# VectorE's queue in a quantised product reordered, and GpSimd's factor chains cut to their powers

## The diff under test

The statistics transposes and the broadcast of the hidden factor move by one output tile (the first later, the second earlier). The order of VectorE's work inside `after` changes: reads of the product first, then requantisation steps, spread over u = 0 to 14 instead of 0 to 7, then the attention head, whose steps come at closer points. `h_sums` of half 1 moves from u = 8 to u = 16. GpSimd keeps one power per factor chain, and VectorE does the operations before and after it. GpSimd also takes the receptance mix (`mix_r`), in two passes, with x1's second half as its scratch. `HEAD_AT` drives TensorE's side too. Semaphore counts are adapted.

```diff
     XN_AT = {(0, 3): 0, (1, 0): 1, (1, 1): 2, (1, 2): 3}
-    HEAD_AT = {2: [0], 4: [1], 6: [2], 7: [3, 4], 8: [5, 6], 106: [7], 108: [8], 110: [9], 112: [10]}
-    QUANT_AT = {u: u for u in range(8)}
+    HEAD_AT = {2: [0], 3: [1], 4: [2], 5: [3, 4], 6: [5, 6], 106: [7], 108: [8], 110: [9], 112: [10]}
+    QUANT_AT = {0: 0, 3: 1, 5: 2, 8: 3, 9: 4, 11: 5, 12: 6, 14: 7}
...
-                    if (hf, t) == (0, 1):
+                    if (hf, t) == (0, 2):
                         h_tr(c)
                     if c + 1 < NCH and (hf, t) in XN_AT:
                         xn_tr(c + 1, XN_AT[hf, t])
-                    if (hf, t) == (1, 2):
+                    if (hf, t) == (1, 1):
...
-            e.wait_ge(s_mix, 6 * c + 6)
+            e.wait_ge(s_mixr, 2 * c + 2)
             kvr(2, 0, 512)
...
+            cleared(e, ("hm", c))
+            e.tensor_scalar(hs2[:, 4:8], hs2[:, 4:8], 1e-30, None, ALU.max).then_inc(s_hm, 1)
+        def h_factor(c):
+            r, m = pl[:, 80:84], pl[:, 84:88]
+            e.wait_ge(s_hp, c + 1)
+            own(e.tensor_tensor(m, m, r, ALU.mult))
+            join()
+            own(e.tensor_scalar(m, m, 1e-5, None, ALU.max))
+            join()
+            own(e.reciprocal(pl[:, 88:92], m))
+            join()
+            e.scalar_tensor_tensor(pl[:, 40:44], pl[:, 88:92], 127.0, r, ALU.mult, ALU.mult).then_inc(s_hc, 1)
+            own(e.tensor_scalar(pl[:, 44:48], m, wcol[:, C_MW2:C_MW2 + 1], None, ALU.mult))
+        def l1_factor(c, p):
+            vf, va, f, a, of, g, og, b = lnp_of(p)
+            mean = mvB[:, 4 * p:4 * p + 4].rearrange("q (t s) -> q s t", s=2)[:, 0, :]
+            e.wait_ge(s_l1p, 2 * c + p + 1)
+            e.scalar_tensor_tensor(of, mean, -1.0, f, ALU.mult, ALU.mult).then_inc(s_l1c, 1)
+            own(e.tensor_scalar(g, a, wcol[:, C_SI:C_SI + 1], -1.0, ALU.mult, ALU.mult))
+            join()
+            own(e.tensor_tensor(og, mean, g, ALU.mult))
+            join()
+            own(e.tensor_scalar(og, og, MAGIC, None, ALU.add))
+            own(e.tensor_scalar(g, g, -1.0, None, ALU.mult))
+            e.scalar_tensor_tensor(b, mean, -1.0, a, ALU.mult, ALU.mult).then_inc(s_l1b, 1)
+        def y_factor(c, p):
+            mean = mvC[:, 4 * p:4 * p + 4].rearrange("q (t s) -> q s t", s=2)[:, 0, :]
+            e.wait_ge(s_yp, 2 * c + p + 1)
+            e.scalar_tensor_tensor(lny[:, 8 * p + 4:8 * p + 6], mean, -1.0, lny[:, 8 * p + 2:8 * p + 4],
+                                   ALU.mult, ALU.mult).then_inc(s_yc, 1)
...
+        def h_next(c, p, g):
+            if g == 0:
+                h_scaled(c, p, 0)
+            if g < 7:
+                h_scaled(c, p, g + 1)
+            h_quant(c, p, g)
...
-                    ins = e.bn_aggr(mvB[:, 2 * t:2 * t + 2], st6b[:, 12 * t:12 * t + 12])
-                ins.then_inc(s_x2, 1)
+                    own(e.bn_aggr(mvB[:, 2 * t:2 * t + 2], st6b[:, 12 * t:12 * t + 12]))
+                join()
+                vf, va = lnp_of(p)[0:2]
+                var = mvB[:, 4 * p:4 * p + 4].rearrange("q (t s) -> q s t", s=2)[:, 1, :]
+                e.tensor_scalar(vf, var, 1.0 + EPS, EPS * EPS, ALU.mult, ALU.add)
...
-        def mixes(c, p):
+        def mix_start(c, p):
             if p == 0:
                 first_col(c, xln, xcar)
             cleared(e, ("xh", c, p, 1))
             join()
             now, was = [xln[:, :, o:o + 256] for o in (2 + 256 * p, 1 + 256 * p)]
-            own(e.tensor_tensor(dif(p), now, was, ALU.subtract))
+            e.tensor_tensor(dif(p), now, was, ALU.subtract).then_inc(s_dif, 1)
             if p:
                 own(e.tensor_copy(xcar[:].rearrange("q (k o) -> q k o", o=1), xln[:, :, 513:514]))
-            join()
+            e.wait_ge(s_dif, 2 * c + p + 1)
             mix(p, xk, CMK)
-            if p:
-                tern_evac(c, 0, 3)
-            mix(p, xv, CMV)
-            mix(p, xr, CMR)
...
         def after(c, u):
+            if u < 32:
+                f2_reads(c, u // 16, u % 16)
+            if u in (4, 20):
+                h_diff4(c, u // 16)
+            if u == 16:
+                h_sums(c, 1)
+                l1_factor(c, 0)
+            if u == 31:
+                l1_factor(c, 1)
+            if u in (1, 17):
+                h_diff3(c, u // 16)
             if u in QUANT_AT:
-                if u % 2 == 0:
-                    h_scaled(c, 1, u)
-                    h_scaled(c, 1, u + 1)
-                h_quant(c, 1, u)
+                h_next(c, 1, QUANT_AT[u])
             if c + 1 < NCH and u in HEAD_AT:
                 for k in HEAD_AT[u]:
                     head(c + 1, k)
...
                 if u == S_MADE_AT:
                     s_evac(c + 1)
-            if u < 32:
-                f2_reads(c, u // 16, u % 16)
-            if u in (1, 9):
-                h_diff3(c, u // 8)
-            if u in (4, 20):
-                h_diff4(c, u // 16)
-            if u == 8:
-                h_sums(c, 1)
             if u == 18:
                 xq2(c, 0, 0)
                 xq2(c, 0, 1)
             if 20 <= u <= 23:
                 l1_evac(c, 0, u - 20)
             if u == 26:
-                mixes(c, 0)
+                mix_start(c, 0)
+            if u == 28:
+                mix(0, xv, CMV)
             if u == 34:
                 for k in range(2):
                     l1_evac(c, 1, k)
-                mixes(c, 1)
+                mix_start(c, 1)
+                tern_evac(c, 0, 3)
+                mix(1, xv, CMV)
...
-                    if hf and t % 2 == 0 and c + 1 < NCH:
-                        for t2 in (t, t + 1):
+                    if hf and t != 1 and c + 1 < NCH:
+                        for t2 in {0: (0, 1), 2: (2,), 3: (3,)}[t]:
                             xn_evac(c + 1, t2)
-                    if (hf, t) == (1, 3):
+                    if (hf, t) == (1, 2):
                         f_evac(c)
-                    if (hf, t) == (0, 2):
+                    if (hf, t) == (0, 3):
                         h_stats(c)
                     d = d_wait(("u", c, hf, t))
                     xs = xA[c % 2][:, t * D + hf * 512:t * D + hf * 512 + 512]
                     e.tensor_tensor(xs, Dps[d][:], xs, ALU.add).then_inc(s_bank[d], 1)
+                    if (hf, t) == (0, 3):
+                        h_factor(c)
             for g in range(8):
-                if g % 2 == 0:
-                    h_scaled(c, 0, g)
-                    h_scaled(c, 0, g + 1)
-                h_quant(c, 0, g)
+                h_next(c, 0, g)
...
             for un in range(8):
                 wo_evac(c, un)
+                if un in (4, 7):
+                    y_factor(c, un // 7)
                 after(c, 64 + un)
...
-        def h_chain(c):
...
+        def h_pow(c):
+            e.wait_ge(s_hm, c + 1)
+            e.tensor_tensor(pl[:, 80:88], hs2[:, 0:8], cx[:, 0:8], ALU.pow).then_inc(s_hp, 1)
...
-        def l1_chain(c, p):
...
+        def l1_pow(c, p):
             e.wait_ge(s_x2, 2 * c + p + 1)
-            if 2 * c + p:
-                e.wait_ge(s_xn, 4 * c + 2 * p)
...
+            o = 16 * p
+            e.tensor_tensor(lnp[:, o + 4:o + 8], lnp[:, o:o + 4], cst[:, K_NH:K_NH + 4],
+                            ALU.pow).then_inc(s_l1p, 1)
+        def normed_x(c, p):
+            e.wait_ge(s_l1b, 2 * c + p + 1)
+            a, b = lnp_of(p)[3], lnp_of(p)[7]
             for i in range(2):
                 t = 2 * p + i
                 e.tensor_scalar(x1[:, t * D:(t + 1) * D], xA[c % 2][:, t * D:(t + 1) * D],
-                                pl[:, 74 + i:75 + i], pl[:, 76 + i:77 + i], ALU.mult,
-                                ALU.add).then_inc(s_xn, 1)
-        def y_chain(c, p):
...
+                                a[:, i:i + 1], b[:, i:i + 1], ALU.mult, ALU.add).then_inc(s_xn, 1)
+        def mix_r(c, p):
+            e.wait_ge(s_dif, 2 * c + p + 1)
+            if p == 0:
+                e.wait_ge(s_mm, done["f2", c, 1, "P5"])
+            part = x1[:, 2048:4096].rearrange("q (k t) -> q k t", k=8)
+            own(e.tensor_tensor(part, dif(p), bass.AP(cols, CMR, [[NCOL, 128], [1, 8], [0, 256]]), ALU.mult))
+            e.tensor_tensor(xr[:].rearrange("q (k t) -> q k t", k=8)[:, :, 256 * p:256 * p + 256], part,
+                            xln[:, :, 1 + 256 * p:257 + 256 * p], ALU.add).then_inc(s_mixr, 1)
+            e.wait_ge(s_mixr, 2 * c + p + 1)
+        def y_pow(c, p):
             e.wait_ge(s_x1, 2 * c + p + 1)
...
+            e.tensor_tensor(lny[:, 8 * p + 2:8 * p + 4], lny[:, 8 * p:8 * p + 2], cst[:, K_NH:K_NH + 2],
+                            ALU.pow).then_inc(s_yp, 1)
...
-            h_chain(c)
+            h_pow(c)
             if c == 0:
                 cast_at(("u", 0, 0, 3))
                 cast_at(("q", 1, 1))
                 cast_at(("q", 1, 5))
             if c == 0:
                 cast(2)
-            l1_chain(c, 0)
+            l1_pow(c, 0)
+            normed_x(c, 0)
             if c == 0:
```

(82 more changed lines are left out.)

## What the kernel has to compute

```python
x = L0_attn_x                                   # [16, 2048, 1024]
xn = _layernorm(x)
x = x + attn(xn, wq, bq, wu, bu) + ffn(xn, w1, b1, w2, b2)
#   attn: q = xn@wq.T + bq, k = v = q, 16 heads of 64; softmax(q q^T / 32) q; @ wu.T + bu
#   ffn:  bitlinear(gelu(bitlinear(xn, w1, b1)), w2, b2)
#   bitlinear(h, w): rmsnorm(h), then round(h * 127 / max|h|) per token; w rounded to -1, 0, 1
xn = _layernorm(x)
x = x + rwkv(xn) + ternary(xn)
#   rwkv: n = ln(xn); p = shift(n) by one token
#         k, v, r = (n*mix + p*(1-mix)) @ Wk, Wv, sigmoid(... @ Wr)
#         a = ew*a + exp(k)*v; b = ew*b + exp(k); y = xn + (r * a/(b+1e-8)) @ Wo
#         m = ln(y); y + sigmoid(m@Wfr) * (relu((m + shift(m))/2 @ Wfk)^2 @ Wfv)
#   ternary: round(xn/scale) clipped to 127, times scale, @ (w - 1).T + bias
```

## Where the time went without the edit

| | |
|---|---|
| time, median of 3 (lowest, highest) | 3949.57 us (3948.49, 3959.37) |
| profiled execution, own time; its span | 3955.77 us; 3954.2 us |
| granted TensorE clock, mean of each core | 0.937 to 0.94 |
| busy: PE, DVE, ACT, POOL | 90%, 61%, 58%, 27% |
| PE share of the chain that ended last; issue; DVE | 65%; 8%; 16% |

### One profiled run, no edit

The page is one execution under the profiler, slowest core; times in us unless marked ns, Lnnn a source line. Parts: engine busy times, 40 slices in busy tenths (PEclk is TensorE's granted clock), DMA queues, the critical chain, the costliest instruction groups (busy, mean ns, idle before and its releaser), DMA issues.

```text
span 3954.2 us, 80643 instructions; the slowest of 8 cores (3933.4 to 3954.2 us)
## 1 busy us (share of the span) xinstructions
PE 3545.1 (90%) x26236; PEld 1726.0 (44%) x26236; DVE 2404.0 (61%) x3569; ACT 2309.9 (58%) x5481; POOL 1051.2 (27%) x1199
## 2 busy tenths in 40 slices
PE   5952877999899999999899999999899999998788
PEld 3421433445444454445444454445444454443333
DVE  5578755537764577537764577537764577537752
ACT  5951446755587547755577547755587547754131
POOL 2126412134112412034112422034112412034112
PEclk8556988999999999999999999999999999999999
DMA  9775988854434643354434643364434643363445
GB/s 262 199 210 142 169 207 146 170 197 150 164 120 139 201 168 129 123 195 154 167 117 139 199 170 128 122 196 155 162 123 140 201 167 128 119 198 123 170 144 202
DMA packets 97153, 643.85 MB, mean 163 GB/s; under 512 B 10992, under 2 KB 10992, under 8 KB 32240
## 3 DMA queue, kind: packets, MB, share of 16 engines
q1 hardware_dynamic: 77328, 549.55, 42.1%
q0 software_dynamic: 19424, 89.15, 10.6%
HBM read 643.90 MB, written 61.87 MB: 178 GB/s over the span
## 4 chain that ended last, share of the span: by engine, by line
PE 65%; DVE 16%; issue 8%; DMA 6%; ACT 3%; POOL 1%; DVEq 0%; ACTq 0%; SPq 0%; POOLq 0%
PE ps L688 11%; PE ps L556 11%; PE ps L705 10%; PE ps L319 6%; PE ps L336 6%; PE ps L498 5%; PE ps L609 4%; PE ps L569 2%; DVE H L1329 2%; PE ps L657 2%; PE ps L675 2%; DMA ring<-wb 2%; PE ps L302 2%; ACT E L779 2%; PE ps L593 2%
## 5 line engine op out<-in xcount | busy, mean ns | idle before, releaser
L779 ACT ACTIVATE E<-ps,mcols 128x512 bf16<-128x512 f32 x2048 | 1379.7, 686 | 469.1 <-PE ps L336 455.6
L556 PE MATMUL ps<-xqT,ring 128*128 128x512 bf16 x2048 | 450.7, 383 | 46.0 <-DVE tmp L1138 39.1
L688 PE MATMUL ps<-H,ring 128*128 128x512 bf16 x2048 | 464.0, 379 | 0.0
L705 PE MATMUL ps<-ring,H 128*128 128x512 bf16 x2048 | 461.7, 379 | 0.0
L319 PE MATMUL ps<-qpk 64*128 64x512 bf16 x2048 | 417.6, 408 | 24.9 <-ACT E L779 14.8
L779 ACT ACTIVATION_READ_ACCUMULATOR E<-ps,mcols 128x1 f32 x2048 | 415.4, 203 | 0.0
L336 PEld LDWEIGHTS ps<-V,E 128*128 128x128 bf16 x8192 | 291.8, 101 | 236.7 <-issue 235.0
L336 PE MATMUL ps<-V,E 128*128 128x64 bf16 x8192 | 363.7, 199 | 1.4 <-ACT E L779 1.2
L1665 DVE TENSOR_TENSOR H<-tmp 128x512 bf16<-128x512 f32 x256 | 176.4, 689 | 284.7 <-ACT tmp L968 284.6
L1771 POOL TENSOR_TENSOR tmp<-tmp 128x512 f32<-128x512 f32 x248 | 316.4, 1276 | 119.8 <-ACT tmp L907 107.1
L556 PEld LDWEIGHTS ps<-xqT,ring 128*128 128x128 fp8e4 x2048 | 201.4, 99 | 292.1 <-issue 55.6
(11 more groups left out here) (232 smaller groups left out, 5162.5 us busy)
## 6 DMA issues: line engine op xcount, KB each, us to landing
ring<-wb SPq DMA_DIRECT2D x334, 1024.0 KB, 5.4
ring<-wg SPq DMA_DIRECT2D x112, 1024.0 KB, 5.4
ring<-w SPq DMA_DIRECT2D x64, 512.0 KB, 3.8
wb<-wc POOLq DMA_DIRECT2D x30, 1024.0 KB, 27.5
H<-wl SPq DMA_DIRECT2D x12, 2048.0 KB, 23.4
out<-xA POOLq DMA_DIRECT2D x32, 512.0 KB, 4.4
xA<-x POOLq DMA_DIRECT2D x28, 512.0 KB, 5.9
x<-wl SPq DMA_DIRECT2D x5, 2048.0 KB, 19.8
```

What stands on the lines that cost most here:

```text
L556: i = e.matmul(ps[:], ring8[w % RING][:, k * 512 + j * 128:k * 512 + j * 128 + 128], xqT[:, k * 512:(k + 1) * 512], start=(k == 0), stop=( ...
L688: ins = e.matmul(ps[:], ring[w % RING][:, (fb % 4) * 1024 + k * 128: (fb % 4) * 1024 + k * 128 + 128], ymT[:, k * 512:(k + 1) * 512], star ...
L705: ins = e.matmul(pss[i][:], kkT[:, fb * 512 + t * 128:fb * 512 + t * 128 + 128], ring[w % RING][:, (fb % 8) * 512:(fb % 8) * 512 + 512], s ...
L779: e.activation(out=E[:, es + 512 * a:es + 512 * a + 512], in_=Sps[2 * (s % 2) + a][:], func=AF.Exp, scale=1.0 / 32.0, bias=mcols[:, 2 * pr ...
```

## Forecast, written ahead of the run

TensorE was taken to set the time in seven of eight chunks. Gains of 13 + 15 + 20 + 14 = 62 us, plus some 5, less 8, gave about 60 us net: 3888 us, 8 in 10 between 3852 and 3926.

## On the chip

The kernel now needs 1.0% more time.

The changed kernel is slower: 3993.5 us in the median against 3954.5 us for the kernel before. So read, the times are 3991.0 to 3994.9 us for the changed kernel and 3948.5 to 3959.4 us for the kernel before, ratio 1.0102 (95% interval 1.0076 to 1.0128). Beside the experiments further down, the kernel before took 3947.2 to 3948.7 us.

A forecast was written before the change was run, and what follows sets the result against it.

The forecast's parts named there:

- its two passes on GpSimd: Receptance mix on GpSimd: a half takes 9.4 us, the second half ends close to its product; 8 us taken off.
- The way to slower that the prediction named: GpSimd passes at half speed against VectorE's traffic, second halves 9 us late, low clock: about 3975 us; any slowing over 0.3%: 0.09.
- tokA: TensorE's 22.8 us wait for the input ScalarE writes after GpSimd's factor chain should nearly vanish, saving 20 us.
- The shorter chain: GpSimd's factor chain before tokA shrinks to one power and one VectorE product; part of the 20 us for tokA.
- the mix taken off VectorE: Receptance mix, 3.25 us of VectorE's time before the last product reads, moves to GpSimd; part of tokA's 20 us.
- The statistics transpose: Moved one output tile later, so most of the 14.3 us wait for GpSimd's last sum of squares goes: 13 us.
- The attention head: VectorE's head steps no longer queue behind pairs of requantisation operations: waits fall from 24.5 to about 9 us, counted as 15.
- The second norm: Shorter chains for the second norm save some 5 us, beside the 62 us sum.
- The clock: Matmuls after the tokA wait ran at a low clock; about 2 us a chunk regained, 14 us in all.
- The sum of about 60 us: Net gain over the whole kernel: 62 us, some 5 us for the second norm, less 8 us for GpSimd's passes.

## Looking back

### Why the prediction was wrong

- **The main cause, and the step that failed.** The prediction took the receptance mix off VectorE and priced its two passes on GpSimd only against the product that reads their result: half 1 might be late, 1 us a chunk, 8 us in all. What the passes do to VectorE's other work stood in no term. In fact they hold up VectorE's key and value mixes, which are issued at the same moment: single mix operations took up to 4178 ns instead of 476, the mix line's mean rose from 476 to 969 ns, and TensorE waited 78.0 us for the mixes (4.3 before) and 39.9 us for the product reads queued behind them (7.7 before), 105.9 us more in all. With the receptance mix back on VectorE and nothing else undone, the kernel took 3895 to 3896 us, 97 us less than with it on GpSimd and 1.3% less than the kernel before. With two GpSimd passes of unused result added to that kernel it took 4015 to 4018 us.
- **How it works here.** Each mix operation of VectorE has two inputs in SBUF, beside a column of factors; each of GpSimd's passes reads SBUF. The two then run one after the other: 16 mixes took 13.47 us instead of 6.42, and the extra 7.05 us is near the two passes' 7.79 us. Four GpSimd fills per half, 7.58 us long and reading nothing, left the mixes at a 476 ns median with 486 ns at most, and the kernel at 3894 to 3897 us. The Trainium skill, SBUF — State Buffer, § Who interferes with whom, states this: "A DVE instruction with two SBUF inputs contends with a GpSimd instruction that reads SBUF", not with one that only writes. The runs agree as to what GpSimd does. That VectorE's side needs two SBUF inputs was not tested by a run of its own; the kernel before has one pointer to it, where VectorE's eight operations that read PSUM took 2.64 us with GpSimd's norm beside them (from 1956.28), and the same 2.64 us without it in the kernel with the mix back.
- **Which of the two stands still.** The same section says "Issue order, not op shape, decides who blocks." The traces have both directions: mixes of 3.8 to 4.2 us beside passes of 3.6 to 3.95 us, and, in the kernel with the fills, a pair of GpSimd operations of 6.68 us instead of 2.38 beside mixes of unchanged length. What set the direction in each case stays open: at 1968.5 us the mix that was held up for 3924 ns is recorded 0.04 us before the pass, too close to say which was issued first.
- **The way to slower that the prediction named had the direction turned round.** It had VectorE's traffic slow GpSimd's passes to half speed, so that their result came some 9 us late, for about 3975 us. The passes took 3.72 and 3.95 us on average, 7.7 us a half and less than the 9.4 us forecast for undisturbed ones, and no wait of TensorE for their result appears. VectorE stood still instead: taking 3.25 us of work off it per half made its remaining mixes 7 to 9 us longer.
- **tokA, 20 us expected.** tokA is the normed input that ScalarE writes and TensorE then transposes. Its wait fell from 22.8 to 8.8 us in the changed kernel, but with the mix back on VectorE it was 20.4 us. The fall was no gain: TensorE waits for the product reads just before it waits for tokA, and the two waits together rose from 30.5 to 48.7 us (28.3 with the mix back). Two steps failed. The shorter chain was to bring tokA earlier, but only the first four of GpSimd's small operations stood ahead of ScalarE: from the start of the aggregate to ScalarE's start it was 2.43 us before (1950.11 to 1952.54) and 2.21 us after (1958.84 to 1961.05), since two hand-overs between engines and a power of four columns instead of two (1.02 instead of 0.71 us) replaced them. And the mix taken off VectorE was to bring the last reads earlier by 3.25 us, but the held-up mixes took 13.47 us where all three mixes had taken about 9.6, so the reads came later. ScalarE's own 2.37 us is unchanged.
- **The statistics transpose, 13 us expected: near.** Its wait fell from 14.3 to 2.4 us (2.8 with the mix back on VectorE).
- **The attention head, 15 us expected: near for the two waits named, less in all.** They fell from 24.5 to 10.2 us, and to 11.0 with the mix on VectorE. Of the neighbours, the head's third wait rose from 2.3 to 4.0 us, the wait for its copies of V fell from 5.6 to 0.9 us, and a new one of 7.0 us appeared for VectorE's copies of the attention's results, which now stand behind the product reads. Together that is 32.4 us before and 22.9 us with the mix back.
- **The second norm, 5 us expected:** its wait fell from 12.0 to 3.3 us with the mix on VectorE, 8.7 us, more than forecast.
- **The clock, 14 us expected: the direction was right, the size came out larger.** It is read from the time that the same 26236 matmuls took. TensorE was busy for 3541 us before, 3530 us in the changed kernel and 3517 us with the mix back (means of the cores whose trace has all matmuls), so 11 us less and 24 us less. Right after the wait of 9.37 us for the mixes the clock was 0.50, the 1.2 GHz level, for 5.3 us; with the mix back that wait is 4.2 us in all.
- **The sum of about 60 us was near what the change gives without the mix on GpSimd, about 53 us, but partly by luck:** the terms for tokA (2.4 us measured for 20) and the clock (24 for 14) missed in opposite ways. In the profiles all waits of TensorE together fell by 34 us and its busy time by 24 us, against spans 58 us shorter (means of the cores). In the changed kernel the waits rose by 52 us and the busy time fell by 11, against spans 42 us longer.

### What to carry to other kernels

Before moving work from VectorE to GpSimd, look at what VectorE runs at that moment. If its operations have two SBUF inputs and GpSimd's read SBUF, the two engines took turns here, and a long GpSimd operation stopped a short critical one for its whole length. Look for it in the maximum of a line's durations, since the median shows nothing and a blocked operation counts as busy. And a wait that shrinks after a change is a gain only if TensorE has not lost the same time just before it: put the suspected part back alone and see whether the wait returns.

### What was not expected of the hardware

- VectorE's 256-element mix took 476 ns, and 3.8 to 4.2 us when a GpSimd pass of 3.6 to 3.95 us was under way, about an eightfold length with an unchanged median.
- GpSimd fills of 2048 float32 a partition, 1.8 us each, ran beside the same mixes without any effect on them.
- It goes the other way too: two GpSimd operations of 1024 elements, which read SBUF, took 6.68 us together where they were issued amid VectorE's mixes, and 2.38 us elsewhere.
- A power of four columns on GpSimd took 1.02 us where VectorE was idle and 1.85 us where VectorE had just begun a 1.22 us addition of two SBUF inputs, which fits the same hold-up but was not tested apart.
